# Turning the head stacks by one-pass products, with the pairs of row maxima dealt out anew

### Which function is being tuned?

```python
q, k, v = heads(norm(x) @ Wq), heads(norm(x) @ Wk), heads(norm(x) @ Wv)
q, k = q * cos + rotate(q) * sin, k * cos + rotate(k) * sin
w = softmax(maximum(q @ k.T / sqrt(8) + mask, lowest))
a = tanh(gate) * softmax(q @ heads(ctx @ Wk).T / sqrt(8))
x = x + tanh(g_xattn[1]) * ((w @ v + a @ heads(ctx @ Wv)) @ Wo)
```

### What does the change do?

The turns of the stacks and of the maxima are written as ordinary products with a rounded (`F32R`) identity in place of float32 transposes. The low parts in the stacks are written as `F32R`. In `PAIRS`, pair 4 goes from step 4 to step 3, pair 6 from step 5 to step 4; pair 5 is now the first and pair 6 the second of step 4, and pair 7 stands alone, first, in step 5. The first pair of a step comes before the projections of that step, the second behind them.

```diff
-            PAIRS = ((0,), (1,), (2,), (3,), (4, 5), (6, 7), (), ())
+            PAIRS = ((0,), (1,), (2,), (3, 4), (5, 6), (7,), (), ())
...
-                        mm = pe.transpose(bank[:, q * P:(q + 1) * P],
-                                          stack[:, 4 * g:4 * g + 4, :].rearrange("p h d -> p (h d)"), ident[:])
+                        mm = pe.matmul(bank[:, q * P:(q + 1) * P],
+                                       stack[:, 4 * g:4 * g + 4, :].rearrange("p h d -> p (h d)").bitcast(F32R),
+                                       ident_r[:], start=True, stop=True)
...
-                pe.transpose(ps[:, 0, 0:P], MXS[:].rearrange("p t h w n -> p (t h w n)"), ident[:]
-                             ).then_inc(self.mxt, 1)
+                pe.matmul(ps[:, 0, 0:P], MXS[:].rearrange("p t h w n -> p (t h w n)").bitcast(F32R), ident_r[:],
+                          start=True, stop=True).then_inc(self.mxt, 1)
...
-                dve.tensor_tensor(AS[:, :, 8:16], bank[:, 0:C].rearrange("p (h d) -> p h d", d=HD), AS[:, :, 0:8],
+                dve.tensor_tensor(AS[:, :, 8:16].bitcast(F32R), bank[:, 0:C].rearrange("p (h d) -> p h d", d=HD), AS[:, :, 0:8],
...
-                dve.scalar_tensor_tensor(parts[:, 1], mx, LOWEST, parts[:, 0], ALU.max, ALU.add).then_inc(self.maxed, 1)
+                dve.scalar_tensor_tensor(parts[:, 1].bitcast(F32R), mx, LOWEST, parts[:, 0], ALU.max, ALU.add).then_inc(self.maxed, 1)
...
-                pool.tensor_tensor(QS[:, :, 16:24], T1[:, 0], QS[:, :, 0:8], ALU.subtract).then_inc(self.qkl, 1)
+                pool.tensor_tensor(QS[:, :, 16:24].bitcast(F32R), T1[:, 0], QS[:, :, 0:8], ALU.subtract).then_inc(self.qkl, 1)
...
-                pool.tensor_tensor(KS[:, :, 8:16], T1[:, 1], KS[:, :, 0:8], ALU.subtract).then_inc(self.qkl, 1)
+                pool.tensor_tensor(KS[:, :, 8:16].bitcast(F32R), T1[:, 1], KS[:, :, 0:8], ALU.subtract).then_inc(self.qkl, 1)
```

### What did one profiled run look like?

The page is one execution under the profiler, slowest core; times in us unless marked ns, Lnnn a source line. Parts: engine busy times, 40 slices in busy tenths (PEclk is TensorE's granted clock), DMA queues, the critical chain, the costliest instruction groups (busy, mean ns, idle before and its releaser), DMA issues.

```text
span 769.8 us, 13941 instructions
## 1 busy us (share of the span) xinstructions
PE 685.9 (89%) x5640; PEld 554.8 (72%) x5640; DVE 416.8 (54%) x915; ACT 314.4 (41%) x607; POOL 194.8 (25%) x240
## 2 busy tenths in 40 slices
PE   2866599999999867899999999999884999999998
PEld 1322389999999745677676767676653888888887
DVE  7999845555554334355464646564333455545453
ACT  2122044444444231454546363645252343444442
POOL 7565420000000132042314142332111222222222
PEclk9999799999999976899999999999897999999999
DMA  5343200000000000112020211111120000000000
GB/s 177 114 142 113 74 11 1 1 1 1 1 1 2 14 12 0 44 36 68 16 66 15 62 44 33 44 33 38 34 59 1 0 8 8 8 8 8 8 8 8
DMA packets 20831, 25.36 MB, mean 33 GB/s; under 512 B 2720, under 2 KB 16416, under 8 KB 20512
## 3 DMA queue, kind: packets, MB, share of 16 engines
q1 hardware_dynamic: 20768, 24.47, 11.1%
HBM read 19.75 MB, written 1.05 MB: 27 GB/s over the span
## 4 chain that ended last, share of the span: by engine, by line
PE 74%; DVE 14%; DMA 3%; ACT 2%; SPq 2%; issue 1%; POOL 1%; DVEq 0%; ACTq 0%; PEldq 0%
PE ps L83 16%; PE ps L84 14%; PE ps L85 14%; PE ps L1090 7%; PE ps L1046 5%; PE ps L1071 5%; PE ps L655 4%; PE ps L1052 4%; PE ps L1074 4%; DVE w_lo L231 3%; DVE mixed_t L381 2%; DVE z L373 2%; DVE row_max L1346 2%; SPq L920 2%; DMA q_blocks<-max_t 2%; PE ps L1026 2%
## 5 line engine op out<-in xcount | busy, mean ns | idle before, releaser
L1346 DVE TENSOR_REDUCE row_max<-ps 128x4 f32<-128x512 f32 x128 | 82.5, 687 | 129.4 <-PE ps L1052 129.4
L83 PE MATMUL ps<-w_hi,xt_hi 128*128 128x352 f32 (+4 forms) x368 | 132.9, 361 | 3.0 <-DVE xt_lo L488 1.9
L84 PE MATMUL ps<-w_lo,xt_hi 128*128 128x352 f32 (+4 forms) x368 | 127.3, 346 | 0.0
L85 PE MATMUL ps<-w_hi,xt_lo 128*128 128x352 f32 (+4 forms) x368 | 127.0, 345 | 0.0
L614 ACT ACTIVATE silu_gate<-ps 128x176 f32<-128x176 f32 (+1 forms) x168 | 56.7, 339 | 140.2 <-PE ps L85 139.9
L1274 ACT ACTIVATE probs<-ps 128x1024 f32<-128x1024 f32 x64 | 65.5, 1024 | 58.1 <-PE ps L1074 58.1
L83 PE MATMUL ps<-w_hi,hidden_t_hi 128*128 128x256 f32 (+1 forms) x272 | 81.9, 301 | 0.0
L83 PEld LDWEIGHTS ps<-w_hi,xt_hi 128*128 128x128 f32 x368 | 71.0, 193 | 10.7 <-DVE xt_lo L488 2.7
L84 PE MATMUL ps<-w_lo,hidden_t_hi 128*128 128x256 f32 (+1 forms) x272 | 76.2, 280 | 0.0
L85 PE MATMUL ps<-w_hi,hidden_t_lo 128*128 128x256 f32 (+1 forms) x272 | 76.2, 280 | 0.0
L85 PEld LDWEIGHTS ps<-w_hi,xt_lo 128*128 128x128 f32 x368 | 71.0, 193 | 6.0
(11 more groups left out here) (175 smaller groups left out, 1378.7 us busy)
## 6 DMA issues: line engine op xcount, KB each, us to landing
w_raw<-in_w_ffn SPq DMA_DIRECT2D x32, 404.0 KB, 3.2
q_blocks<-q_t SPq DMA_DIRECT2D x64, 48.0 KB
toeplitz<-in_toep SPq DMA_DIRECT2D x16, 128.0 KB, 2.0
residual<-in_x SPq DMA_DIRECT2D x2, 512.0 KB, 4.5
ctx_t<-in_ctx_t SPq DMA_DIRECT2D x1, 1024.0 KB, 6.9
wa_raw<-in_w_attn SPq DMA_DIRECT2D x1, 1024.0 KB, 4.8
q_blocks<-max_t SPq DMA_DIRECT2D x64, 8.0 KB
out<-residual SPq DMA_DIRECT2D x8, 128.0 KB, 1.7
```

The lines of the kernel that those rows point to most:

```text
L83: pe.matmul(out, hi, w_hi, start=first, stop=False)
L84: pe.matmul(out, hi, w_lo, start=False, stop=False)
L85: return pe.matmul(out, lo, w_hi, start=False, stop=last)
L1346: dve.tensor_reduce(MX[:, r, part, :, at:at + 2].rearrange("p w j -> p j w"), ps[:, k % 2, :].rearrange("p (j w s) -> p j w s", j=2, w=2), ...
```

### What were the times without the change?

| | |
|---|---|
| median of 3 runs (lowest to highest) | 773.92 us (772.37 to 774.47) |
| the profiled execution, and its span | 771.58 us, 769.8 us |
| TensorE busy in the span | 685.9 us (89%) |
| VectorE, ScalarE, GpSimd busy | 416.8, 314.4, 194.8 us |
| share of TensorE in the chain that ended last | 74% |
| one pair of maxima in that chain (L1046 x4, then L1052 x4, at 444.92) | 0.53 + 0.43 us |
| TensorE busy, granted clock, 400 to 455 us (steady bodies) | 52.32 of 55 us, 1.00 |
| TensorE busy, granted clock, 545 to 555 us (body 6) | 8.62 of 10 us, 0.71 |

### What was predicted before the run?

TensorE was taken as the bound: time changes only with its own work or its wait for the turned maxima. 0.9 + 2.4 + 0.9 - 1.4 - 1.4 = +1.4 us gave 775.3 us, range 770.5 to 779.0 us.

### Did it help?

Run time went up by 1.5%.

The changed kernel took 788.64 us as the median of four executions (779.91 to 792.89), beside 773.72 us before; the ratio is 1.0153, with a 95% interval of 1.0106 to 1.0200. A second set on another occasion gave 789.59 us (778.15 to 790.53) against 774.04, ratio 1.0123 (1.0022 to 1.0224), with the same picture in its trace.

What follows compares the result with a forecast made beforehand.

Steps and rivals of the forecast that it cites:

- That a turn costs nearly the same in either form: Turns of stacks and maxima: 0.105 us per float32 transpose, 0.116 us per rounded product of the same 128 columns.
- That the new product form therefore costs 0.9 us and nothing more: Five turns and the maxima's ahead of each body's wait, some before the first body: 0.9 us added in all.
- That the steady bodies stay at full clock: In steady bodies TensorE runs at full clock, hardly idles; only regular wait is for turned maxima, 10.1 us in seven.
- That pair 7 ahead of the adapter projection delays the stacks, 0.4 us a body and 2.4 us in all: Step 5: projection ends 0.96 us later; part swallowed, turned maxima and next body 0.4 us later, 2.4 us in six bodies.
- That body 0 loses 0.9 us and body 6 gains 2.8: Body 0 waits for VectorE's reductions, +0.9 us; body 6 loses one wait, -1.4 us, and its clock falls later, -1.4 us.
- The forecast's way to the other side: Clock losses in body 6 and run-in shortened, step-5 delay swallowed: about 770.5 us; chance of faster by over 0.3%: 0.25.

### Why was the prediction wrong?

The main cause of the measured outcome is TensorE's clock, which falls to 1.2 GHz in two places where the float32 transposes had kept it up more often, and this is tied to the rounded type of the turns. One place is the run-in, the stretch ahead of body 0 that makes the first two sequences' stacks and the first maxima, with body 0 behind it; the other is the wait at the end of a steady body. Of the 21.3 us that the longest execution took more, 11.2 lie in the start and length of body 0 and 6.3 in bodies 1 to 5, beyond what the order costs there. With float32 transposes put back everywhere and the new order kept, the kernel took 773.79 us, as before (ratio 1.0000, 0.9982 to 1.0018). With rounded turns in the run-in alone it took 781.53 us, in the bodies alone 780.82, in both 788.64.

**That a turn costs nearly the same in either form: right.** The forecast read 0.105 us for a float32 transpose and 0.116 us for a rounded product of the same size, and added 0.9 us in all. With the products alone, bodies 1 to 5 took 35.57 us against 35.53, so the direct cost is 0.04 us a body. Where other work follows, a group of four turns costs 0.05 us more (0.78 against 0.73), and the wait at the body's end is shorter for it, 1.20 us in place of 1.26. How the forecast comes to 0.9 us cannot be worked out again from the numbers that it gives: at 0.011 us a turn, the 25 turns of a body make 0.28 us.

**That the new product form therefore costs 0.9 us and nothing more: this is the step that failed.** It priced the turns by their duration and took the clock of 1.00 in the bodies, and its ups and downs ahead of them, as given whatever the turns are made of. In the run-in, from 262 to 315 us, the granted clock was 0.71 in all three traces with float32 transposes there, and 0.61 to 0.66 in all seven traces with rounded turns. In the changed kernel it then stayed at the lower level well into body 0 (0.64 from 315 to 340 us, against 1.00 before). Body 0 began 4.4 us later and took 8.8 us more, 1.9 of them by the order alone. It began at 311.97 to 314.85 us in the three traces with float32 transposes in the run-in, and at 316.36 to 319.44 us in the seven without. The loss behind it varies: with rounded turns everywhere and only pair 7 put behind the adapter projection, body 0 took 34.43 us in the trace and the kernel 774.70 us.

**That the steady bodies stay at full clock: wrong for the pair of changes.** Before, each body ended in a wait of about 1.26 us for the turned maxima, behind eight turns, and kept 1.00. In the changed kernel the same wait of 1.27 us was followed by half clock in most bodies, and a body took 37.6 us in place of 36.1, some 6 us in bodies 2 to 5. Filling 0.95 us of that wait with products that nobody needs brought every one of these bodies back to 36.1 us and clock 1.00. With float32 transposes in the bodies, the same order and waits of 1.35 us, they stayed at 36.06 us and clock 1.00.

**That pair 7 ahead of the adapter projection delays the stacks, 0.4 us a body and 2.4 us in all: right.** The delay shows as a wait of 0.48 us for the low part of the query stack in six bodies, and with the order alone bodies 1 to 5 took 0.53 us more each, 2.6 us together. The wait for the turned maxima itself grew by only 0.1 us. Issued behind that projection, the pair cost nothing: 35.56 us a body.

**That body 0 loses 0.9 us and body 6 gains 2.8: right in sign, and the first about right in size.** With the order alone body 0 took 1.9 us more, 1.1 of them in the foreseen wait for VectorE's reductions and 0.5 in the delay of the stacks. Body 6 took 4.3 us less: one wait of 1.4 us was gone, as foreseen, and its granted clock went from 0.91 to 1.00. Of that gain 2.1 us were lost again behind body 6, where the clock was 0.95 in place of 0.97. In the changed kernel the clock fell within body 6 as before, and 1.1 us of the gain was left.

**The forecast's way to the other side** was more full clock in the run-in and in body 6. Its subject was right and its direction was not: the clock did move the time, but it fell more than before, and the kernel became slower, by 14.9 us between the medians.

What stays open is why the rounded turns let the clock fall. No row shows what the clock's control counts. TensorE's busy time in the trace does not tell the kernels apart: in four microseconds around the wait it was 2.74 us before and 2.73 us in the changed kernel. The product form is not needed for it, since rounded transposes lose the clock too (782.50 us); float32 data in product form was not run. That a rounded turn counts for less than a float32 one would fit all ten traces; it was only argued. Also open is why, with rounded turns everywhere, bodies of 35.6 us (the old order, or pair 7 behind the projection) kept their clock in the traces and bodies of 36.1 us did not. Their waits at the body's end were a little shorter, 1.19 to 1.23 us, where every trace that lost the clock there had 1.26 us or more; with float32 transposes waits of up to 1.39 us lost nothing. In each trace the fall, once it had come at one body's end, came at every following one up to the end of body 5; this looks like a matter of where the waits fall in time. Neither the length of the wait nor its place was tried by itself.

The Trainium skill, in "TensorE: Matmul & The Clock Gate", Part 4, says that a transpose in TensorE's transpose mode "doesn't count as PE-busy the same way" and that the full clock does not engage for it. By that rule, turning transposes into products should have helped the clock. These runs show the opposite for float32 transposes: the clock was higher with them (0.71 against 0.61 to 0.66 in the run-in), and the measurement decides. With rounded data, transposes and products lost it alike in the run-in (0.63 and 0.61).

### What carries over to other kernels?

Where TensorE keeps its clock across regular waits, a change of its instructions is not priced by their durations alone: read the granted clock in small windows around each regular wait, and ask what stands before that wait. A product that takes the same time as a transpose is no gain to be had, and replacing float32 transposes by rounded ones can cost the clock. Needless products in a short regular wait can be worth more than they cost, here 1.5 us a body for four products in a gap of 1.27 us. Here that only repaired a loss that the change had brought: the kernel was still 0.9% slower than before.

### What was not expected of the hardware?

A wait of 1.27 us, once in 36 us, was enough to lose the full clock behind rounded turns, and waits of up to 1.39 us were not behind float32 ones. The rounded products' weight loads have a median of 192 ns where the float32 transposes' have 141, and the bodies grew by only 0.04 us. A transpose of rounded data is the shortest of the three kinds of turn (249 ns against 273 and 275), and its kernel was still 1.3% slower than the one before.
